# An embedding, attention and feed-forward kernel: the weight work, the first weighing of a segment, the projections and the maxima in another order

## The edit

- `TURN_AT` goes from 2 to 3 ticks behind a segment. The first weighing of every segment but the first moves one tick later, between the two halves of the tick; the others stay behind the second half.
- The queries of both token tiles are projected in one group of 256 columns (7 later groups for 14 single ones), and the early output projection in 4 groups of 256 columns for 8 of 128.
- GpSimd, not VectorE, scales a segment's 8 maxima and splits them into two fp16 parts, in three operations; VectorE transposes them behind the next unit's maximum.
- ScalarE's 8 clips of w1 and 8 absolute sums of w2 are put five ticks apart from tick 23, alternating in part. All of w1 is summed by tick 16 (before 20).
- VectorE's w2 clips move from ticks 115 to 122 to tick 124 (six of them) and behind the loop (two).
- The x2 stages of the first two tiles are all put in tick 115 on VectorE; the transposes `xt 0`, `xt 1` and the product `u 0` move to ticks 121, 125 and 129. The lists behind the loop are in another order, with two more `busy` groups on TensorE.

```diff
 PV_LAG = 2
 SLOTS = 2 * PV_LAG
 OUTPUTS_AT = PV_LAG
-TURN_AT = OUTPUTS_AT
+TURN_AT = OUTPUTS_AT + 1
 NORMALISE_AT = TURN_AT + 1
...
-SLACK_STEPS = (4, 7)
-W1_ABS_STEPS = [-11, -8, -5, -2, 7, 12, 15, 20]
-W2_ABS_AT = 60
+
+W1_ABS_STEPS, EXTRA_FIRST, EXTRA_STEPS = [-11, -8, -5, -2, 7, 10, 13, 16], 23, 5
+EXTRAS = "ccacacacacacacaa"
 MEAN_AT = 3
-CLIP_SLACK, CLIP_FIRST, ROUND_EARLY = (1, 5), 29, 3
-ROUND_FIRST, ROUND_SLACK = 93, (2, 5, 6, 7)
+ROUND_SLACK = (4, 5, 7, 0, 1)
...
-def piece_steps(first, slack):
-
-    return [k for k in range(first, STEPS) if k % TB in slack][:W_CHUNKS]
...
-ABS_STEPS = [W1_ABS_STEPS, piece_steps(W2_ABS_AT, SLACK_STEPS)]
-CLIP_STEPS = [piece_steps(CLIP_FIRST, CLIP_SLACK), [STEPS - LEAD + c for c in range(W_CHUNKS)]]
-ROUND_STEPS = [[k - ROUND_EARLY for k in CLIP_STEPS[0]], piece_steps(ROUND_FIRST, ROUND_SLACK)]
+def round_steps(abs_steps):
+
+    return [k for k in range(abs_steps[-1] + MEAN_AT + 1, STEPS) if k % TB in ROUND_SLACK][:W_CHUNKS]
+
+
+def extra_steps(kind):
+
+    return [EXTRA_FIRST + EXTRA_STEPS * i for i, extra in enumerate(EXTRAS) if extra == kind]
+
+
+ABS_STEPS = [W1_ABS_STEPS, extra_steps("a")]
+CLIP_STEPS = [extra_steps("c")]
+ROUND_STEPS = [round_steps(steps) for steps in ABS_STEPS]
...
+def weighed_at(k):
+
+
+    tile = k - PV_LAG
+    late = 0 < tile - 1 < STEPS and (tile - 1) % TB == 0
+    return [tile - 1] if late else [], [tile] if 0 <= tile < STEPS and (tile == 0 or tile % TB) else []
...
 QK_PARTS = [("k", 0, 0), ("q", 0, 0), ("q", 0, 1), ("k", 1, 0)] + \
-           [("q", m, half * HT + a) for half in range(QH) for m in range(QM) for a in range(HT) if (half, m) != (0, 0)]
+           [("q", m, half * HT) for half in range(QH) for m in range(QM) if (half, m) != (0, 0)]
...
-BESIDE = [(-1, "values", 0), (0, "query", 4), (1, "query", 5), (2, "keys", 0), (3, "query", 6), (4, "keys", 1),
-          (5, "query", 7), (6, "values", 1), (7, "values", 2), (9, "values", 3), (10, "values", 4), (12, "values", 5),
-          (13, "values", 6), (14, "values", 7), (18, "query", 8), (23, "query", 9), (34, "query", 10), (39, "query", 11),
-          (50, "query", 12), (55, "query", 13), (66, "query", 14), (71, "query", 15), (82, "query", 16),
-          (87, "query", 17), (90, "turned", 0), (95, "turned", 1)] + \
-         [(98 + 8 * (i // 2) + 5 * (i % 2), "out", i) for i in range(HT * DC)]
+OUT_COLS = 2 * P
+BESIDE = [(-1, "values", 0), (0, "query", 4), (2, "keys", 0), (3, "query", 5), (4, "keys", 1), (6, "values", 1),
+          (7, "values", 2), (9, "values", 3), (10, "values", 4), (12, "values", 5), (13, "values", 6), (14, "values", 7),
+          (20, "query", 6), (36, "query", 7), (52, "query", 8), (68, "query", 9), (84, "query", 10), (90, "turned", 0),
+          (95, "turned", 1)] + [(100 + 8 * i, "out", i) for i in range(HT * D // OUT_COLS)]
+
+
+BESIDE_COLS = {"keys": BANK, "turned": BANK, "query": HQ, "values": P, "out": OUT_COLS}
...
-            to = q_parts[:, :, n, a * P:(a + 1) * P]
-            return to, ps_q[:, a * P:(a + 1) * P] if i in FIRST_QUERIES else beside_bank("query", i)
+            if i in FIRST_QUERIES:
+                return q_parts[:, :, n, a * P:(a + 1) * P], ps_q[:, a * P:(a + 1) * P]
+            return q_parts[:, :, n, a * P:a * P + HQ], beside_bank("query", i)
...
+            def max_rows(s):
+
+                per_tile = UNITS // ROW_TILES
+                raw = unit_max[:, s % 2, :].rearrange("p (x c) -> p x c", x=ROW_TILES)
+                parts = max_parts[:, 0:MAX_ROWS * UNITS].rearrange("p (x r c) -> p x r c", x=ROW_TILES, r=MAX_ROWS)
+                pool.wait_ge(S.s1_read, UNITS * (s + 1))
+                if s > 0:
+                    pool.wait_ge(S.max_t, s)
+                scaled = max_scaled[:].rearrange("p (x c) -> p x c", x=ROW_TILES)
+                link(pool.tensor_scalar(scaled, raw, -1.0 / MAX_SCALE, None, ALU.mult))
+                link(pool.tensor_copy(parts[:, :, 0, 0:per_tile], scaled))
+                pool.tensor_tensor(parts[:, :, 1, 0:per_tile], scaled, parts[:, :, 0, 0:per_tile],
+                                   ALU.subtract).then_inc(S.max_p, 1)
+
+            ffn = pool_stages(pool)
...
             for k in range(-LEAD, STEPS):
+                if k + LEAD < len(unit_of) and unit_of[k + LEAD][1] == UNITS - 1:
+                    max_rows(unit_of[k + LEAD][0])
...
                 for w, c in weights_at(k - 1, CLIP_STEPS):
-                    if w == 0:
-
-                        pool.wait_ge(S.clipped[0], c + 1)
-                        load_piece(1, W1_ORDER[c])
+
+                    pool.wait_ge(S.clipped[0], c + 1)
+                    load_piece(1, W1_ORDER[c])
...
-            def max_rows(s):
-
-                per_tile = UNITS // ROW_TILES
-                raw = unit_max[:, s % 2, :].rearrange("p (x c) -> p x c", x=ROW_TILES)
-                parts = max_parts[:, 0:MAX_ROWS * UNITS].rearrange("p (x r c) -> p x r c", x=ROW_TILES, r=MAX_ROWS)
-                dve.wait_ge(S.s1_read, UNITS * (s + 1))
-                link(dve.tensor_scalar(parts[:, :, 0, 0:per_tile], raw, -1.0 / MAX_SCALE, None, ALU.mult))
-                link(dve.scalar_tensor_tensor(out=parts[:, :, 1, 0:per_tile], in0=raw, scalar=-1.0 / MAX_SCALE,
-                                              in1=parts[:, :, 0, 0:per_tile], op0=ALU.mult, op1=ALU.subtract))
+            def turn_max_rows(s):
+
+                dve.wait_ge(S.max_p, s + 1)
                 if s >= 2:
                     dve.wait_ge(S.max_st, 16 * (s - 1))
                 dve.transpose(max_turned[:, s % 2, :], max_parts[:]).then_inc(S.max_t, 1)
...
-                t, n = divmod(i, DC)
-                to = M.h[:, t, n * P:(n + 1) * P]
+                t, n = divmod(i, D // OUT_COLS)
+                to = M.h[:, t, n * OUT_COLS:(n + 1) * OUT_COLS]
                 dve.wait_ge(F.wo_early, i + 1)
                 dve.tensor_tensor(to, beside_bank("out", i), to, ALU.add).then_inc(F.h1_early, 1)
...
-            ffn = vector_stages(dve)
+            def clip(c):
+
+                piece = W1_ORDER[c]
+                dve.wait_ge(S.rounded, W_CHUNKS + c + 1)
+                link(dve.tensor_scalar(quantised(1, piece), chunk[piece], ROUND, 1.0, ALU.subtract, ALU.min))
+                dve.tensor_scalar(quantised(1, piece), quantised(1, piece), -1.0, None, ALU.max).then_inc(S.clipped[1], 1)
...
                 if k + LEAD < len(unit_of):
                     unit_maximum(k + LEAD)
-                    if unit_of[k + LEAD][1] == UNITS - 1:
-                        max_rows(unit_of[k + LEAD][0])
-                for w, c in weights_at(k, CLIP_STEPS):
-                    if w == 1:
-                        dve.wait_ge(S.rounded, W_CHUNKS + c + 1)
-                        piece = W1_ORDER[c]
-                        link(dve.tensor_scalar(quantised(w, piece), chunk[piece], ROUND, 1.0, ALU.subtract, ALU.min))
-                        dve.tensor_scalar(quantised(w, piece), quantised(w, piece), -1.0, None,
-                                          ALU.max).then_inc(S.clipped[1], 1)
+
+                if k + LEAD > 0 and (k + LEAD) % UNITS == 0 and k + LEAD <= len(unit_of):
+                    turn_max_rows((k + LEAD) // UNITS - 1)
...
-                for w in after_abs(k, MEAN_AT + 1):
+                for w in after_abs(k, MEAN_AT):
...
                     dve.reciprocal(col(w_scale, w), col(w_mean, w)).then_inc(S.mean, 1)
+            dve.wait_ge(S.late, 4 * 16)
             for kind, t in stages(FFN_VECTOR):
                 ffn[kind](t)
...
                 for c in range(DC):
-                    last = pe.matmul(out, wq[:, c, m * P:(m + 1) * P], x_tile(a)[:, c], start=(c == 0),
-                                     stop=(c == DC - 1))
+                    last = pe.matmul(out, wq[:, c, m * P:(m + 1) * P], x_own[:, c, a * P:a * P + out.shape[1]],
+                                     start=(c == 0), stop=(c == DC - 1))
...
             for k in range(-LEAD, STEPS + DRAIN):
                 unit = k + LEAD if k + LEAD < len(unit_of) else None
-                weighed = k - PV_LAG if PV_LAG <= k < STEPS + PV_LAG else None
+                weighed = weighed_at(k)
                 items = tick_items(k) if 0 <= k < STEPS else [None, None]
                 for half in range(2):
                     if unit is not None:
                         unit_half(unit, half)
                     if items[half] is not None:
                         scores(*items[half])
-                if weighed is not None:
-                    weigh(weighed)
+                    for tile in weighed[half]:
+                        weigh(tile)
                 s = outputs_at(k, TURN_AT)
                 if s is not None:
                     turn(s)
...
+                    pe.wait_ge(S.clipped[0], W_CHUNKS)
                 for kind, t in stages(EARLY_TENSOR.get(k, "")):
                     ffn[kind](t)
...
+                if (kind, t) == ("f2", 0):
```

(81 more changed lines are left out.)

## What the kernel has to compute

```python
h = W_eff[x]                                  # W.at[token_indices].add(delta), 4 x 1024 tokens, D = 512
h = h + attention(layernorm(h))               # 32 heads of 16, 8 key/value heads
h = h + ffn(layernorm(h))                     # inner 2048

# attention: q, k, v = x @ Wq, x @ Wk, x @ Wv ; softmax(q k^T / 4) v ; @ Wo
# ffn:
xq = act_quant(rms_norm(x))                   # round(x * 127 / max|x|) per row
w1q = weight_quant(w1)                        # clip(round(w / mean|w|), -1, 1) * mean|w|
u = gelu(silu(xq @ w1q.T + b1))
y = layer_norm(u) * ln_g + ln_b
out = act_quant(rms_norm(y)) @ weight_quant(w2).T + b2
```

## Where the time went without the edit

| | value |
|---|---|
| time, median of 3 runs | 343.95 us |
| the profiled execution | 338.87 us, its slowest core's span 337.1 us |
| TensorE busy | 286.4 us (85%) |
| VectorE busy | 266.4 us (79%) |
| ScalarE busy | 250.2 us (74%) |
| GpSimd busy | 84.8 us (25%) |
| in 100 to 150 us of the span | TensorE 43.38, VectorE 43.03, ScalarE 44.76 us busy |
| in 240 to 262 us | TensorE 14.90, VectorE 13.60, ScalarE 12.41 us busy, granted TensorE clock 0.84 |
| in 262 to 300 us | VectorE 30.96, ScalarE 35.54 us busy |

### Profiler output for the unedited kernel

How to read it: one execution, slowest core, us unless ns; L and a number is a source line. 1 busy time by engine, 2 the same in 40 slices (tenths; PEclk the granted TensorE clock), 3 DMA queues, 4 the chain that set the end, 5 groups by cost and what they waited for, 6 DMA issues and landing times.

```text
span 337.1 us, 6159 instructions; the slowest of 8 cores (331.4 to 337.1 us)
## 1 busy us (share of the span) xinstructions
PE 286.4 (85%) x2251; PEld 126.5 (38%) x2258; DVE 266.4 (79%) x415; ACT 250.2 (74%) x460; POOL 84.8 (25%) x140
## 2 busy tenths in 40 slices
PE   4698899999988988988999979999929996495985
PEld 4287555332332332332332333433302542142642
DVE  4671789789899879888988866899991388999791
ACT  3376465789979889889989955678836799998352
POOL 6756100110013224210000013420540059062210
PEclk9999999999999999999999987999996999698799
DMA  3996572561002242345413401000000000000001
GB/s 105 151 174 180 183 156 53 132 158 55 14 16 88 79 135 87 86 134 148 137 41 126 146 6 33 1 4 0 4 0 2 0 1 0 2 0 0 32 33 62
DMA packets 14998, 23.31 MB, mean 69 GB/s; under 512 B 3352, under 2 KB 10360, under 8 KB 14584
## 3 DMA queue, kind: packets, MB, share of 16 engines
q0 software_dynamic: 3728, 14.94, 17.2%
q1 hardware_dynamic: 11240, 7.97, 8.8%
HBM read 19.50 MB, written 3.34 MB: 68 GB/s over the span
## 4 chain that ended last, share of the span: by engine, by line
PE 43%; DVE 22%; ACT 14%; issue 11%; DMA 5%; POOL 4%; ACTq 0%; SPq 0%; DVEq 0%; POOLq 0%
PE banks L1109 14%; PE banks L1077 13%; ACT probs L854 6%; DVE unit_max L696 5%; PE banks L949 4%; DMA attn<-in_W,idx 3%; PE banks L1093 3%; PE banks L992 2%; DVE work L1502 2%; DVE f_ymx L1508 2%; PE banks L1588 2%; DVE work L1494 2%; DVE w2q L749 2%; PE banks L1580 1%; PE banks L1119 1%
## 5 line engine op out<-in xcount | busy, mean ns | idle before, releaser
L696 DVE TENSOR_REDUCE unit_max<-banks 128x1 f32<-128x1024 f32 x128 | 150.0, 1218 | 13.2 <-PE banks L1077 12.7
L854 ACT ACTIVATE probs<-banks 128x512 f32<-128x512 f32 x256 | 137.7, 602 | 29.8 <-PE banks L1093 28.2
L1109 PE MATMUL banks<-probs,v 128*32 128x256 f32 x1024 | 84.2, 402 | 8.9 <-ACT o L860 8.8
L1093 PE MATMUL banks<-q,k 50*128 50x512 f16 x256 | 80.4, 393 | 12.4 <-DVE attn L719 5.9
L1077 PE MATMUL banks<-k,q 48*128 48x512 f16 x256 | 78.4, 385 | 1.0 <-DVE unit_max L696 0.7
L1109 PEld LDWEIGHTS banks<-probs,v 128*32 128x32 f32 x1024 | 21.0, 109 | 56.7 <-ACT probs L854 33.4
L581 POOL TENSOR_SCALAR work<-work,w_scale 128x1024 f32<-128x1024 f32 x16 | 17.8, 1116 | 69.7 <-PE banks L1093 69.7
L1077 PEld LDWEIGHTS banks<-k,q 48*128 48x128 f16 x256 | 14.5, 94 | 44.8 <-issue 24.8
L1093 PEld LDWEIGHTS banks<-q,k 50*128 50x128 f16 x256 | 17.9, 93 | 28.6 <-ACT probs L854 14.4
L1347 PE MATMUL banks<-w1q,xq_t 128*128 128x512 bf16 x62 | 16.3, 416 | 5.1 <-ACT xq_t L1361 5.0
L949 PE MATMUL banks<-x_own_t,wq_sb 128*128 128x128 f32 x128 | 17.8, 282 | 0.0
(11 more groups left out here) (181 smaller groups left out, 410.0 us busy)
## 6 DMA issues: line engine op xcount, KB each, us to landing
work<-in_w1t POOLq DMA_DIRECT2D x8, 512.0 KB, 6.0
work<-in_w2t POOLq DMA_DIRECT2D x8, 512.0 KB, 4.9
q_dram<-w2q SPq DMA_DIRECT2D x24, 64.0 KB
q<-q_dram SPq DMA_DIRECT2D x14, 96.0 KB
k<-k_dram SPq DMA_DIRECT2D x4, 288.0 KB, 6.3
wo_sb<-in_wo POOLq DMA_DIRECT2D x1, 1024.0 KB, 7.8
b_sb<-in_b POOLq DMA_DIRECT2D x1, 1024.0 KB, 5.9
ln_g_sb<-in_ln_g POOLq DMA_DIRECT2D x1, 1024.0 KB, 8.3
```

The lines of the kernel that those rows point to most:

```text
L696: dve.tensor_reduce(unit_max[:, s % 2, c:c + 1], banks[:, bank:bank + 2, :], AXY, ALU.max).then_inc(S.s1_read, 1)
L854: act.activation(probs[:, k % SLOTS, x], score_bank(use_at["item", k, x]), ACT.Exp).then_inc(S.exp, 1)
L1093: pe.matmul(score_bank(use), k6[rows, g, kt * P:(kt + 1) * P], q6[rows, half, g * TILE_HEADS:(g + 1) * TILE_HEADS, :], start=True, stop=Tr ...
L1109: last = pe.matmul(banks[j * VW:(j + 1) * VW, PV_BANK, 0:HQ], v[:, kt, g, :], probs[:, k % SLOTS, x, jt, :], start=(kt == 0), stop=(kt == ...
```

## Timing with the edit

Run time went up by 5.5%.

The changed kernel takes 357.75 us (median of 4 runs, 354.43 to 358.19) against 341.15 us before (median of 4, 337.54 to 345.48): a ratio of 1.0553, 95% interval 1.0415 to 1.0691. It is slower by 5.5%, where 14 us less were forecast.

What follows compares the result with a forecast made beforehand. No engine alone was taken as the limit, but the handovers between three nearly level engines, and the matmuls. Gains of 4.5 + 4 + 2 + 2 + 0.5 + 1 = 14 us take 344 to 330 us, 8 chances in 10 for 321 to 340.

Steps and rivals of the forecast that it cites:

- The split of the maxima: In the attention loop, VectorE loses two operations of 0.17 us in 16 segments, 5.4 us of busy time; counted as 2 us gained.
- The stand at the end of the loop: TensorE stands 5.88 us because the normalisation freeing a score bank queues behind w2 clips and x2 stages; 4.5 us gained.
- The risk named in the prediction: The x2 block delays transposes and normalisation, the later second gelu the tail by 5 us: about 348 us; slower over 2%: 0.06.
- The late first weighing: Each segment's first weighing waits for ScalarE's copy of the last outputs, 8.8 us in 15 waits; half counted, 4 us gained.
- The projections: The 256-column projections stream as many columns but save handovers between small groups; 2 us gained.
- the 5-tick spacing: The weight work on ScalarE is only spread more thinly; 0.5 us gained.
- the clips: In the tail, two clips of about 1.1 us each join VectorE's list; with the earlier product, 1 us gained.
- the earlier first product: In the tail the first product starts a little earlier; with two clips added on VectorE, 1 us gained.

## Looking back

### Why the prediction was wrong

The forecast was 330 us, within 321 to 340; the kernel took 357.75 us. The main cause of the measured outcome is the way of a segment's maxima: with the split given back to VectorE alone the kernel took 341.0 us instead of 357.8. The second is the x2 chain (the feed-forward input of the first two tiles) queued on VectorE in tick 115, ahead of segment 13's normalisation: moved to tick 116 alone, 347.2 us. With both taken back it took 332.0 us, 0.976 of the kernel before.

- **The split of the maxima was priced as a gain of 2 us by VectorE's busy time. This is the step that failed most.** The busy time did fall (266.4 to 258.0 us). But the split is a link in a chain of latencies: last maximum, split, transpose, store, load, first score of the next segment. TensorE already waited 0.2 to 1.6 us on that chain in the first two segments, and that row was there to be read in the waits of the kernel before. In the later segments there was room, but little: in segment 8 the rows were there some 5.7 us behind the last maximum (an estimate from the transfer's packets in the trace) and were wanted at 8.1 us. The other parts of the change shortened this to 6.2 us, and the handover to GpSimd together with the transpose's place behind the next unit's maximum made the store 0.9 us later there, 0.5 to 1.7 us by segment. The price of the late store was 16.7 us, with waits of 6.9 to 15.0 us by core where the kernel with the split on VectorE has 0 to 3.1 us.
- **Why 0.9 us cost so much** is the place of the large transfers. They are queued on GpSimd at fixed ticks. With the split on VectorE the Wo load was issued 0.8 us behind the two 2 KB loads of the rows; with the split on GpSimd it was issued 1.6 us ahead of them, and the first score came 6.2 us behind them. With the large loads two ticks later, and nothing else touched, it came 2.95 us behind them and the kernel took 348.2 us. A large load ahead does not always cost: in segment 12 of the changed kernel one was issued 0.5 us ahead of the rows' loads and TensorE did not wait, as the score there was due only 8.8 us behind the last maximum. The Trainium skill states in "DMA: Bandwidth & Descriptors", under "Queues, rings and completion order", that an engine takes turns between its queues a packet at a time and that a semaphore's increment lands only after every earlier write of that engine, across its queues. The trace does not put the delay at the semaphore: the rows' four packets of 1 KB begin only 5.5 us behind the issue, at 164.5 us, just as the last 4 KB packets of the Wo load end, and from the last of them to the first score it is 0.6 us. (They begin 0.9 us behind the issue in segment 8 of the kernel before, 2.5 us with the split on VectorE.) So the trace agrees with the turns at most in this way, that one turn took in all that was left of the large load; a change of turn after every 4 KB is not what it shows. The cost of the place is shown by the runs, and what exactly holds the small packets back stays open.
- **A stand of TensorE is paid twice, by the clock.** The windows of the changed kernel around its 5.1 us wait for segment 8's rows and behind it, and of the kernel with the split on VectorE from the same segment's store on, each on its slowest core (us; busy us of PE, PEld, DVE, ACT, POOL with instructions; granted clock, DMA share, GB/s):

```profile
155.49:165.20 9.71, 4.60 (x48) 1.19 (x48) 4.98 (x6) 5.37 (x10) 0.81 (x2) 0.87 0.62 178
165.20:172.00 6.80, 6.80 (x51) 1.59 (x53) 4.48 (x4) 4.62 (x9) 0.55 (x3) 0.68 0.03 10
```

```profile
150.92:158.00 7.08, 7.08 (x69) 1.92 (x65) 7.05 (x8) 6.69 (x14) 1.49 (x2) 1.00 0.46 112
158.00:164.00 6.00, 5.90 (x60) 1.90 (x59) 5.50 (x10) 5.49 (x12) 0.00 (x0) 1.00 0.47 168
```

Behind the stand TensorE is busy all the time and gets on more slowly: the granted clock is 0.68 over those 6.8 us, that is partly 1.2 and partly 2.4 GHz. A group of eight weighing matmuls spans 1.08 us at the lower level where it spans 0.64 at the higher. Where there was no stand the clock stays at 1.00. The Trainium skill says in "TensorE: Matmul & The Clock Gate", under "What's actually happening", that the throttled state is the default and activity releases it; this row agrees, as the same group spans 1.08 us at 168 us and 0.64 us again at 170 us. Behind the 8.6 us wait for segment 13's normalisation, which ends at 262 us, the same happens, with a granted clock of 0.59 from 262 to 270 us. In the whole loop from 57 us on TensorE was busy for 191.2 us at a granted clock of 0.92, against 185.9 us at 0.97 with the split on VectorE, for nearly the same instructions. These 5.4 us and the 11.9 us of waits for the rows that fell away (15.0 to 3.1 us) make up 17 of the 18 us by which the loop became shorter on the slowest core.
- **The stand at the end of the loop was forecast to shrink, with 4.5 us gained. It grew from 5.9 to 9.5 us.** The prediction took the clips ahead of the normalisation for the cause in the kernel before, and they are indeed out of its way now. But it looked at the last but one segment's normalisation in the changed kernel as well. The one that is late is a segment earlier: the late weighing moved every normalisation one tick on, from tick 115 to 116 for segment 13, and so behind the x2 block of tick 115. That block holds VectorE for 8.9 us (252.63 to 261.50), waits for GpSimd included. The risk named in the prediction, that the block holds up a normalisation as long as the clips did, is what happened, but it was given as the unlikely case; ticks of both lists side by side would have shown it.
- **The late first weighing was forecast to halve 8.8 us of waits.** The mechanism was right and the effect on the waits larger: 1.1 us is left. With the weighing put back, the changed kernel nevertheless took 346.0 us, because the same edit moves the normalisations: the 9.5 us wait fell to 0.2 us. What the late weighing gains in time is only contained in the 2.4% that the rest of the change brings.
- **The projections, the 5-tick spacing and the clips** were put at 2, 0.5 and, with the earlier first product, 1 us. No run isolates them. Moving the projections' place by three ticks changed nothing (357.84 us). The part behind the loop was 0.5 us shorter on the slowest core of one profile each, small as forecast.
- With the two causes out, the kernel is 2.4% faster than the one before on the same chip, about 8 us (an estimate from the ratio, 6 to 11 us). So the rest of the change does bring a gain, but no single term of the 14 us is confirmed by it, and that these 332.0 us lie near the forecast of 330 is in part luck: that kernel goes without the split on GpSimd, for which 2 us were counted. What was missing were two couplings between lists, each of about one tick.

### What to carry to other kernels

Before an operation is moved off a busy engine, ask whether anything waits for its result through a store and a load; if that chain ends within a few microseconds of its use, its latency is the price, not the busy time. Where small, urgent transfers and large, patient ones share the chip, place the large ones by what they must come behind, not by a tick that happens to be free: here a store that left 0.5 to 1.7 us later cost 16.7 us. And when a constant moves a family of events by one tick, list what stands in those ticks on every engine.

### What was not expected of the hardware

- Two loads of 2 KB issued 1.6 us behind a 1 MB load and 4.2 us behind a 512 KB load let the first score start after 6.24 us; issued 0.5 us ahead of the 1 MB load, after 2.95 us. Their packets began 5.5 us behind the issue in the first case and 1.1 us in the second, against 0.9 us where no large load was near.
- An 8 KB store issued 0.7 to 0.8 us behind a 512 KB load was seen after 3.35 to 3.5 us, issued 0.2 us ahead of it after 2.0 us.
- The issue of three stores of 64 KB, right behind the rows' loads, took 3.08 us of the queue in the changed kernel and 1.77 us in the kernel with the split on VectorE.
- GpSimd's three small operations (128x8) took 0.19 to 0.23 us each, hardly more than the 0.17 us of VectorE's, and the first started 0.1 us behind its operand. In segment 8 they took 0.8 us together, and the transpose began 0.5 us behind them: of the 0.9 us about half is GpSimd's and half the place behind the next unit's maximum. The two were not tried apart.

Left open: what ScalarE's 5-tick spacing and the 256-column groups bring by themselves, whether the late weighing gains time in a kernel without the rows' waits, whether the split on GpSimd would cost as much with the room that the kernel before had, and what holds the small packets back. None of these was tried alone.
